# First attention in column tiles: scores of 32 tokens each, values written already transposed

## The chip, the cores and the metric

The kernel runs on one core of one Trainium2 chip. The metric is the device time of one execution in microseconds (us). The five engines named below are TensorE (PE in the rows; PEld is its loading of the stationary operand), VectorE (DVE), ScalarE (ACT), GpSimd (POOL) and SyncE (SP).

## The reference

The program is two layers on 2048 tokens of 256 features: a tokeniser, a first linear attention, a first mixture of experts, a second linear attention and a second mixture of experts. The change touches the first attention alone. Cut to what matters there:

```python
h = tokeniser(x)                       # 2048 tokens in groups of 16, 256 features
x = layernorm(h)
Q = elu(x @ Wq.T + bq) + 1             # 16 heads of 16 features
K = elu(x @ Wk.T + bk) + 1
V = x @ Wv.T + bv
KV = einsum('bshd,bshe->bhde', K, V)   # sums over the 16 tokens of a group
Z = 1 / (einsum('bshd,bhd->bsh', Q, K.sum(1)) + 1e-6)
out = einsum('bshd,bhde,bsh->bshe', Q, KV, Z)
h = h + out.reshape(b, s, 256) @ Wo.T + bo
```

The kernel computes this with the order of the products turned round: scores of every pair of tokens of a group, then scores times values, then a division by the sum of the scores.

## The kernel before

The stages run one behind the other, with all engines meeting between them, so what this stage gains or loses, the program gains or loses. The stage is `stage_attention0`. It goes through 16 tiles of 128 tokens (eight groups of 16). Everything is float32. Each engine runs its own list of instructions in order; semaphores tie the lists together. A pass p (function `passes`, passes 0 to 17) works on several tiles at once: p projects tile p, while tiles p-1 and p-2 are further on.

- TensorE, per tile: `tokens` turns the normalised tile (two transposes); `project` makes queries and keys with features on the partitions (8 matmuls, L741) and values with tokens on the partitions (2 matmuls, L746); `scores` makes, for each of 16 heads, a 128x128 matrix of scores of all pairs of the tile's tokens (L754); `values` multiplies each by the head's 16 values and a column of ones, so that the 17th column is the denominator (L764); `turned` transposes the result (L771); `combine` multiplies by Wo (L778). Scores and values go in four groups of four heads, interleaved by hand with `turned`, `combine` and the next tile's `tokens`.
- VectorE: layer norm (`centre`, L634), bias and minimum (`features_in`, L826, L830, L833), the feature map's last step (`features_out`, keys L838 and queries L840), the mask that keeps pairs of one group (`masked`, L847, four times a tile), denominators and division (`normed`, L856 to L858), and the addition to h with the new moments (`residual`, L867, L869, L609).
- ScalarE: three copies or functions a tile: `take_xT` (L702), the exponential (L706), `take_yT` (L711).
- GpSimd: `spread` (L689) multiplies the keys by a mask for each of the eight heads of a 128-feature half, so that a matmul over 128 partitions sums one head alone (`kh`). Before the first tile it writes the masks and the ones.

A float32 matmul shows as two weight loads and two matmul records in the profile.

Of the kernel before, what the change touches and what calls it, by code (L numbers as in the profile page):

```python
# [14 lines left out]
P = 128  # L15
# [623 lines left out]
def stage_attention0(K, weights):  # L639
# [8 lines left out]
    VW = D0 + 1  # L648
    with ExitStack() as ctx:
# [3 lines left out]
        same = sb("a_same", [P, 4, P])  # L653
        head = sb("a_head", [P, HC])
        xn = sb("a_xn", [P, 2, D])
# [5 lines left out]
        kh = sb("a_kh", [P, 2, DC * HC, P])  # L661
        v = sb("a_v", [P, 2, H0, VW])
        sc = sb("a_sc", [P, 2, 4, P])
        den = sb("a_den", [P, 2, H0])
        rden = sb("a_rden", [P, 2, H0])
        y = sb("a_y", [P, 2, D])
        yT = sb("a_yT", [P, 2, D])
        ps = lambda name: ctx.enter_context(nc.psum_tensor(name, [P, 512], F32))
        ps_x, ps_qk, ps_v, ps_o, ps_yT, ps_w = (ps("a_ps_" + n) for n in ("x", "qk", "v", "o", "yT", "w"))
        ps_s = [ps(f"a_ps_s{b}") for b in range(2)]  # L670
        loaded, masks, ones_set = weights.loaded, K.sem("a_masks"), K.sem("a_ones_set")
        norm = norm_sems(K, "a")
        names = ("xn_ready xT_ps xT_ready qk_ps v_ps qk_ready low_in low_ready q_ready k_ready kh_ready v_ready "
                 "s_ps s_ready o_ps o_read y_ready yT_ps yT_ready w_ps h_ready moved steps").split()
# [3 lines left out]
        @block.gpsimd  # L678
        def _(pool):
            batch_mask(pool, same, NPOS, masks, causal=False)  # L680
            head_mask(pool, head, HC, D0, masks, 3)
            pool.memset(v[:, :, :, D0:VW], 1.0).then_inc(ones_set, 1)

            def spread(a):

                pool.wait_ge(S["k_ready"], a.t + 1)
                wait(pool, S["s_ps"], (a.t - 1) * 4)
                for c in range(DC):
                    last = pool.tensor_tensor(out=kh[:, a.b, c * HC:(c + 1) * HC, :],  # L689
                                              in0=k[:, a.b, c:c + 1, :].broadcast_to([P, HC, P]),  # L690
                                              in1=head[:, :].rearrange("p (h a) -> p h a", a=1).broadcast_to([P, HC, P]), op=ALU.mult)
                last.then_inc(S["kh_ready"], 1)
            over(pool, 0, NT, spread)

        @block.scalar
        def _(act):
            root_norm(K, act, norm)

            def take_xT(a):
                act.wait_ge(S["xT_ps"], a.t + 1)  # L700
                wait(act, S["v_ps"], a.t - 1)
                act.activation(xT[:, a.b, :], ps_x[:, 0:D], ACT.Copy).then_inc(S["xT_ready"], 1)  # L702

            def exps(a):
# [3 lines left out]
            def take_yT(a):  # L708
                act.wait_ge(S["yT_ps"], a.t + 1)
                wait(act, S["w_ps"], a.t - 1)  # L710
                act.activation(yT[:, a.b, :], ps_yT[:, 0:D], ACT.Copy).then_inc(S["yT_ready"], 1)  # L711

            def step(p):
                if has(p, -2):
                    take_yT(p.at(-2))
                if has(p, 0):
                    exps(p)
                if has(p, 1):
                    take_xT(p.at(1))
            take_xT(tile(0))  # L720
            passes(act, step)

        @block.tensor
        def _(pe):
# [9 lines left out]
            def project(a):  # L734
# [8 lines left out]
                last.then_inc(S["qk_ps"], 1)  # L743
                wait(pe, S["v_ready"], a.t)
# [4 lines left out]
            def scores(a, g):  # L749
                n = a.t * 4 + g  # L750
                wait(pe, S["s_ready"], n - 1)
                for j in range(4):
                    hd = g * 4 + j
                    last = pe.matmul(ps_s[g % 2][:, j * P:(j + 1) * P], kh[:, a.b, hd, :], q[:, a.b, hd // HC, :], start=True, stop=True)  # L754
                last.then_inc(S["s_ps"], 1)

            def values(a, g):
                n = a.t * 4 + g
                pe.wait_ge(S["s_ready"], n + 1)
                if g == 0:  # L760
                    wait(pe, S["o_read"], a.t)
                for j in range(4):
                    hd = g * 4 + j
                    last = pe.matmul(ps_o[:, hd * VW:(hd + 1) * VW], sc[:, g % 2, j, :], v[:, a.b, hd, :], start=True, stop=True)  # L764
                last.then_inc(S["o_ps"], 1)

            def turned(a):
                pe.wait_ge(S["y_ready"], a.t + 1)
                wait(pe, S["yT_ready"], a.t)
                for c in range(DC):  # L770
                    last = pe.transpose(ps_yT[:, c * P:(c + 1) * P], y[:, a.b, c * P:(c + 1) * P], K.ident[:, :])  # L771
                last.then_inc(S["yT_ps"], 1)

            def combine(a):
                pe.wait_ge(S["yT_ready"], a.t + 1)
# [5 lines left out]
            def step(p):  # L781
                a = p.at(-1)
                if has(p, 0):
                    project(p)
                if has(p, -1):
                    pe.wait_ge(S["kh_ready"], a.t + 1)
                    pe.wait_ge(S["q_ready"], a.t + 1)
                    pe.wait_ge(S["v_ready"], a.t + 1)
                    scores(a, 0)
                if has(p, -2):  # L790
                    turned(p.at(-2))
                if has(p, -1):
                    scores(a, 1)
                    values(a, 0)
                if has(p, -2):
                    combine(p.at(-2))
                if has(p, -1):
                    scores(a, 2)
                    values(a, 1)
                    scores(a, 3)  # L800
                    values(a, 2)
                if has(p, 1):
                    tokens(p.at(1))
                if has(p, -1):
                    values(a, 3)
# [4 lines left out]
        def _(dve):  # L810
# [4 lines left out]
            dve.wait_ge(ones_set, 1)  # L815
# [5 lines left out]
            def features_in(a):  # L821

                dve.wait_ge(S["qk_ps"], a.t + 1)
                wait(dve, S["s_ps"], (a.t - 1) * 4)
                wait(dve, S["kh_ready"], a.t - 1)
# [5 lines left out]
                dve.wait_ge(S["v_ps"], a.t + 1)  # L831
                wait(dve, S["o_ps"], (a.t - 1) * 4)
                dve.tensor_tensor(out=v[:, a.b, :, 0:D0], in0=ps_v[:, 0:D].rearrange("p (h e) -> p h e", h=H0),  # L833
                                  in1=bv[:, :].rearrange("p (h e) -> p h e", h=H0), op=ALU.add).then_inc(S["v_ready"], 1)

            def features_out(a):
                dve.wait_ge(S["low_ready"], a.t + 1)
                dve.scalar_tensor_tensor(out=k[:, a.b, :, :], in0=qk[:, a.b, 2:4, :], scalar=0.0, in1=low[:, a.b, 2:4, :],  # L838
                                         op0=ALU.max, op1=ALU.add).then_inc(S["k_ready"], 1)
                dve.scalar_tensor_tensor(out=q[:, a.b, :, :], in0=qk[:, a.b, 0:2, :], scalar=0.0, in1=low[:, a.b, 0:2, :],  # L840
                                         op0=ALU.max, op1=ALU.add).then_inc(S["q_ready"], 1)

            def masked(a, g):
                n = a.t * 4 + g
                dve.wait_ge(S["s_ps"], n + 1)
                wait(dve, S["o_ps"], n - 1)
                dve.tensor_tensor(out=sc[:, g % 2, :, :], in0=ps_s[g % 2][:, :].rearrange("p (j m) -> p j m", j=4),  # L847
                                  in1=same[:, :, :], op=ALU.mult).then_inc(S["s_ready"], 1)

            def normed(a):  # L850

                chain.start(a.t * 2)
                dve.wait_ge(S["o_ps"], a.t * 4 + 4)
                wait(dve, S["yT_ps"], a.t - 1)
                o = ps_o[:, 0:H0 * VW].rearrange("p (h e) -> p h e", h=H0)
                chain.done(dve.tensor_scalar(out=den[:, a.b, :], in0=o[:, :, D0], scalar1=1e-6, scalar2=None, op0=ALU.add))  # L856
                chain.done(dve.reciprocal(rden[:, a.b, :], den[:, a.b, :]))
                dve.tensor_tensor(out=y[:, a.b, :].rearrange("p (h e) -> p h e", h=H0), in0=o[:, :, 0:D0],  # L858
                                  in1=rden[:, a.b, :].rearrange("p (h a) -> p h a", a=1).broadcast_to([P, H0, D0]),
                                  op=ALU.mult).then_inc(S["y_ready"], 1)  # L860
                dve.wait_ge(S["y_ready"], a.t + 1)
                dve.sem_inc(S["o_read"], 1)
# [9 lines left out]
            def step(p):  # L872
                a = p.at(-1)
# [4 lines left out]
                if has(p, -1):  # L878
                    masked(a, 0)
# [6 lines left out]
                if has(p, -1):  # L886
                    masked(a, 2)
                    masked(a, 3)
                    normed(a)
            centre(tile(0))  # L890
            passes(dve, step)


def batch_mask(pool, m, width, sem, causal):

    pool.memset(m[:, :, :], 1.0).then_inc(sem, 1)
# [5 lines left out]
                       pattern=[[0, 4], [-width, G], [0, width]], channel_multiplier=1).then_inc(sem, 1)  # L902
# [3 lines left out]
                       pattern=[[0, 4], [width, G], [1 if causal else 0, width]], channel_multiplier=-1).then_inc(sem, 1)  # L906
# [1598 lines left out]
```

## Time and profile before

| | |
|---|---|
| runs of the kernel before | 1688.7, 1688.79, 1692.04 us (median 1688.79) |
| the profiled execution | 1691.95 us, its span 1690.2 us |
| PE / DVE / ACT / POOL busy in the span | 86% / 67% / 44% / 45% |
| mean granted TensorE clock | 0.943 of full speed |
| the first attention | from about 341 to 533.5 us of the span |

The busy shares are means over seven stages with different limits; a stage is read in its own window. A row of the timeline gives the start, then the duration of a merged group of instructions of one engine, its line, operation and tiles, how many there were (xN), and in brackets how long the engine had been idle and what released it.

### The profile page before, as it was taken

Reading aid. Unit: us, or ns where it says so; the run is one execution under the profiler, and the core shown is the slowest. Engines: PE = TensorE matmul, PEld = TensorE weight load, DVE = VectorE, ACT = ScalarE, POOL = GpSimd, SP = SyncE. Lnnn points to the kernel's source line nnn. Section 1 sums busy time; section 2 is a strip of 40 time slices with the busy share of each in tenths; the row PEclk is TensorE's granted clock in tenths of the full one; section 3 lists DMA queues with packets and bytes.
Section 4 is the critical chain, followed back from the end, with each engine's and each line's share of the span. In section 5 each row is a group of like instructions: output and inputs, shape, how many; then the busy total and the mean of one; then the engine's idle time right before and its main releaser. Section 6 shows DMA issues by size and latency. Waiting matters only on the chain. (4 is left out here: it accounts for less than half of the span.)

```text
span 1690.2 us, 28938 instructions
## 1 busy us (share of the span) xinstructions
PE 1460.3 (86%) x9639; PEld 1163.9 (69%) x9639; DVE 1131.1 (67%) x2363; ACT 746.4 (44%) x1351; POOL 765.8 (45%) x424
## 2 busy tenths in 40 slices
PE   3998898979998887765889888888768999999997
PEld 2887777879997554442667666676756677777775
DVE  7999992766664369885877877777536354444445
ACT  3666665511111236562434334343243366666661
POOL 0000000233331039983545354544242769999980
PEclk9999999989997798977999999999958999999999
DMA  4233330000000212437000000000011355565534
GB/s 202 105 145 149 131 130 0 0 1 1 0 0 18 86 42 100 139 84 146 1 1 1 0 0 0 0 0 1 0 52 40 137 217 196 208 225 205 194 137 162
DMA packets 53475, 137.59 MB, mean 81 GB/s; under 512 B 13568, under 2 KB 38496, under 8 KB 47264
## 3 DMA queue, kind: packets, MB, share of 16 engines
q1 hardware_dynamic: 49664, 126.45, 21.7%
q0 software_dynamic: 3744, 10.29, 1.7%
q8 instruction: 37, 0.61, 0.1%
q14 instruction: 30, 0.25, 0.0%
HBM read 118.15 MB, written 18.58 MB: 81 GB/s over the span
## 5 line engine op out<-in xcount | busy, mean ns | idle before, releaser
L2143 PE MATMUL g_u<-g_xg,w_b 128*128 128x256 bf16 x1518 | 172.5, 275 | 1.2 <-POOL w_b L1233 1.2
L1639 POOL TENSOR_TENSOR b_fold<-b_feat 128x1024 f32<-128x1024 f32 x32 | 75.1, 2347 | 215.0 <-ACT b_feat L1679 215.0
L2143 PEld LDWEIGHTS g_u<-g_xg,w_b 128*128 128x128 bf16 x1518 | 147.9, 99 | 22.2 <-POOL w_b L1233 1.4
L2155 PE MATMUL g_d<-w_b,g_hb 128*128 128x256 bf16 x1116 | 162.5, 275 | 0.0
L447 PE MATMUL ps_mean<-x,diag 128*128 128x256 f32 x512 | 119.7, 394 | 45.7 <-ACT diag L406 45.7
L2319 DVE TENSOR_TENSOR g_hf<-g_silu,g_u 128x256 f32<-128x256 f32 x186 | 75.8, 420 | 119.3 <-ACT g_silu L2260 119.0
L1753 PE MATMUL b_ps_f<-wb,b_xb 128*128 128x512 bf16 x576 | 140.2, 391 | 12.6 <-POOL b_xb L1651 10.3
L447 PEld LDWEIGHTS ps_mean<-x,diag 128*128 128x128 f32 x512 | 99.8, 197 | 64.9 <-ACT diag L406 45.9
L2155 PEld LDWEIGHTS g_d<-w_b,g_hb 128*128 128x128 bf16 x1116 | 94.5, 97 | 64.4 <-issue 39.1
L1395 POOL TENSOR_TENSOR h<-h,e_rnd 128x512 f32<-128x512 f32 x64 | 133.3, 2118 | 8.2 <-ACT e_rnd L1451 8.0
L1233 POOL TENSOR_TENSOR w_b<-w_f,w_b 128x2816 bf16<-128x2816 f32 x24 | 132.7, 5528 | 5.5 <-ACT w_b L1218 5.5
L1693 ACT ACTIVATE b_fT<-b_ps_t 128x512 f32<-128x512 f32 x128 | 69.1, 592 | 146.1 <-PE b_ps_t L1764 146.1
L1645 POOL TENSOR_TENSOR b_feat<-b_feat,b_frec 128x2048 f32<-128x2048 f32 x32 | 130.7, 4086 | 0.0
L497 POOL TENSOR_TENSOR shift<-shift,pos 128x256 f32<-128x256 f32 x1 | 0.7, 724 | 276.3 <-SPq L473 276.3
L455 PE MATMUL ps_var<-x,diag 128*128 128x256 f32 x512 | 113.2, 379 | 1.7 <-ACT x L411 1.7
L689 POOL TENSOR_TENSOR a_kh<-a_k,a_head 128x1024 f32<-128x1024 f32 x32 | 63.3, 1997 | 109.9 <-DVE a_k L838 109.9
L2260 ACT ACTIVATE g_silu<-g_u 128x256 f32<-128x256 f32 x186 | 67.4, 376 | 99.2 <-PE g_u L2143 87.6
L455 PEld LDWEIGHTS ps_var<-x,diag 128*128 128x128 f32 x512 | 97.2, 190 | 15.3 <-ACT x L411 2.1
L1753 PEld LDWEIGHTS b_ps_f<-wb,b_xb 128*128 128x128 bf16 x576 | 57.4, 100 | 71.7 <-POOL b_xb L1651 11.1
L1679 ACT ACTIVATE b_feat<-b_feat 128x2048 f32<-128x2048 f32 x32 | 61.2, 1912 | 86.9 <-DVE b_feat L1873 86.9
L354 DVE CUSTOM_DVE_ANT_0 prod<-x,wproj 128x256 f32<-128x256 f32 x256 | 89.7, 420 | 10.2 <-DMA x<-in_x 10.0
L2323 DVE TENSOR_TENSOR g_hb<-g_hf,g_hb 128x1280 bf16<-128x1280 f32 x31 | 49.5, 1595 | 69.3 <-ACT g_hb L2268 69.3
(258 smaller groups left out, 3368.6 us busy)
## 6 DMA issues: line engine op xcount, KB each, us to landing
w_f<-in_f_up SPq DMA_DIRECT2D x24, 1408.0 KB
x<-in_x SPq DMA_DIRECT2D x16, 2048.0 KB, 7.7
w_f<-in_f_down SPq DMA_DIRECT2D x24, 640.0 KB
e_grow<-gates SPq DMA_DIRECT2D x8, 1024.0 KB, 4.7
g_xr<-slots SPq DMA_DIRECT2D x23, 260.0 KB, 6.9
slots<-zero SPq DMA_DIRECT2D x1, 5888.0 KB, 23.1
w_f<-expert_outputs SPq DMA_DIRECT2D x8, 512.0 KB, 8.2
e_wu_f<-in_f_up SPq DMA_DIRECT2D x8, 352.0 KB, 5.3
```

What stands on the lines that cost most here:

```text
L354: last = dve.tensor_tensor_reduce(out=prod[:, k, :], in0=x[:, a.k, k * D:(k + 1) * D], in1=wproj[:, :], scale=1.0, scalar=0.0, op0=ALU.mul ...
L447: last = pe.matmul(ps_mean[a.b][:, 0:D], diag[:, a.k, k * P:(k + 1) * P], x[:, a.k, k * D:(k + 1) * D], start=(k == 0), stop=(k == BLK - 1))
L455: last = pe.matmul(ps_var[a.b][:, 0:D], diag[:, a.k, k * P:(k + 1) * P], x[:, a.k, k * D:(k + 1) * D], start=(k == 0), stop=(k == BLK - 1))
L1233: pool.tensor_tensor(out=b[:, slot, 1, 0:up], in0=f[:, s, 0:up], in1=b[:, slot, 0, 0:up], op=ALU.subtract).then_inc(self.low_up, 1)
L1395: pool.tensor_tensor(out=hs, in0=hs, in1=rnd[:, (n.k * NO + j) % 4, :], op=ALU.add).then_inc(S["added"], 1)
L1639: pool.tensor_tensor(out=fold[:, j, :, :], in0=f[:, :, 0:half], in1=f[:, :, half:F1], op=ALU.add).then_inc(S["folded"], 1)
L1645: pool.tensor_tensor(out=f, in0=f, in1=frec[:, s, :].rearrange("p (h a) -> p h a", a=1).broadcast_to([P, 2 * H1, F1]), op=ALU.mult).then_i ...
L1693: act.activation(fT[:, g % 2, j, :, :], ps_t[b][:, :].rearrange("p (h m) -> p h m", h=HG), ACT.Copy).then_inc(S["t_read"], 1)
L1753: last = pe.matmul(out[:, cols], xb[:, a.b, xh, c * P:(c + 1) * P], wb[:, wh, j, c, cols], start=(i == 0), stop=(i == len(parts) - 1))
L2143: last = pe.matmul(ps_u[bank][:, half * SB:(half + 1) * SB], wb[:, slot, wh, w0:w0 + P], x(xh, kc), start=(i == 0), stop=(i == len(parts) ...
L2155: last = pe.matmul(ps_d[n.b][:, a * D:(a + 1) * D], hb[0:w, n.b, hh, c, a * P:(a + 1) * P], wb[0:w, slot, wh, w0:w0 + D], start=(i == 0), ...
L2319: dve.tensor_tensor(out=hf[0:w, n.b, c, :], in0=silu[0:w, c % 2, :], in1=other, op=ALU.mult).then_inc(S["hf_ready"], 1)
```

## The change

Scores. The 128 queries and keys of a tile are cut into four parts of 32 tokens. The queries, no longer the keys, are spread by the head mask (`qh`). For each half of the features and each part g, one matmul has the 32 keys of the part as its stationary operand, on column tile g of the array (`tile_position=(0, g*32)`), and the part's 32 queries of all eight heads as 256 moving columns. So a tile has 8 score matmuls in the place of 16, and only the pairs within each part of 32 are made.

Masking. The scores of 32 x 16 heads x 32 lie on 128 partitions. They have to be put on the diagonal blocks of `sc`, which is set to zero once. VectorE does the first part with one product (`nearby`), ScalarE the other three with six scaled copies (`far`: part times group of 16).

Values. The result is wanted with features on the partitions. For each pair of heads, a matmul has the 128x32 block of one head's values with zeros for the other head as its stationary operand and that head's 128x128 `sc` as moving operand; two such matmuls add up. The same is done with a block of ones, which gives the denominators spread over the features. In all 32 matmuls of 128 columns, on four column tiles, in the place of 16. The division is now of 128x256 by 128x256 (`den`, `rden`), and its result is `yT`: the transposes L771 and the copy L711 go.

Order. Values run one pass later than before, `residual` too; TensorE's pass is queries and keys of p, scores of p-1, values of p-2, values' projection of p, tokens of p+1, combine of p-2. `nearby` and `normed` follow `features_out` on VectorE. Before the first tile GpSimd clears `v`, `ones` and both buffers of `sc`, and VectorE and ScalarE wait for it.

```diff
             batch_mask(pool, same, NPOS, masks, causal=False)
             head_mask(pool, head, HC, D0, masks, 3)
-            pool.memset(v[:, :, :, D0:VW], 1.0).then_inc(ones_set, 1)
+            pool.memset(v[:, :, :, :], 0.0)
+            pool.memset(ones[:, :, :], 0.0).then_inc(blank_set, 1)
+            pool.wait_ge(blank_set, 1)
+            for s in range(2):
+                pool.memset(ones[:, s, s * D0:(s + 1) * D0], 1.0)
+            for b in range(2):
+                last = pool.memset(sc[:, b, :, :], 0.0)
+            last.then_inc(blank_set, 1)
...
-                pool.wait_ge(S["k_ready"], a.t + 1)
+                pool.wait_ge(S["q_ready"], a.t + 1)
...
+            def far(a):
+                act.wait_ge(S["s_ps"], a.t + 1)
+                wait(act, S["o_ps"], a.t - 1)
+                for g in range(1, Q):
+                    rows = slice(g * W, (g + 1) * W)
+                    for s in range(2):
+                        last = act.activation(sc[rows, a.b, :, g * W + s * NPOS:g * W + (s + 1) * NPOS],
+                                              ps_s[a.b][rows, :].rearrange("p (h m) -> p h m", h=H0)[:, :, s * NPOS:(s + 1) * NPOS],
+                                              ACT.Copy, scale=near[rows, s * NPOS:s * NPOS + 1])
+                last.then_inc(S["s_far"], 1)
             def step(p):
-                if has(p, -2):
-                    take_yT(p.at(-2))
                 if has(p, 0):
                     exps(p)
+                if has(p, -1):
+                    far(p.at(-1))
                 if has(p, 1):
                     take_xT(p.at(1))
...
-            def scores(a, g):
...
+            def scores(a):
+                pe.wait_ge(S["k_ready"], a.t + 1)
+                pe.wait_ge(S["qh_ready"], a.t + 1)
+                wait(pe, S["s_near"], a.t - 1)
+                wait(pe, S["s_far"], a.t - 1)
+                for c in range(DC):
+                    for g in range(Q):
+                        cols = slice(g * W, (g + 1) * W)
+                        last = pe.matmul(ps_s[a.b][cols, c * HC * W:(c + 1) * HC * W], k[:, a.b, c, cols],
+                                         qh[:, a.b, c * HC:(c + 1) * HC, cols], start=True, stop=True, tile_position=(0, g * W))
                 last.then_inc(S["s_ps"], 1)
-            def values(a, g):
...
+            def values(a):
+                pe.wait_ge(S["s_near"], a.t + 1)
+                pe.wait_ge(S["s_far"], a.t + 1)
+                pe.wait_ge(S["v_ready"], a.t + 1)
+                wait(pe, S["y_ready"], a.t)
+                for c in range(DC):
+                    for what in range(2):
+                        for s in range(2):
+                            for g in range(Q):
+                                hd = c * HC + 2 * g + s
+                                last = pe.matmul(ps_o[g * W:(g + 1) * W, (what * DC + c) * P:(what * DC + c + 1) * P],
+                                                 ones[:, s, :] if what else v[:, a.b, hd, :], sc[:, a.b, hd, :],
+                                                 start=(s == 0), stop=(s == 1), tile_position=(0, g * W))
                 last.then_inc(S["o_ps"], 1)
             def step(p):
                 if has(p, 0):
-                    project(p)
+                    project_qk(p)
                 if has(p, -1):
...
+                    scores(p.at(-1))
+                if has(p, -2):
+                    values(p.at(-2))
+                if has(p, 0):
+                    project_v(p)
+                if has(p, 1):
+                    tokens(p.at(1))
                 if has(p, -2):
                     combine(p.at(-2))
...
+            def nearby(a):
+                dve.wait_ge(S["s_ps"], a.t + 1)
+                wait(dve, S["o_ps"], a.t - 1)
+                rows = slice(0, W)
+                dve.tensor_tensor(out=sc[rows, a.b, :, rows], in0=ps_s[a.b][rows, :].rearrange("p (h m) -> p h m", h=H0),
+                                  in1=near[rows, :].rearrange("p (a m) -> p a m", a=1).broadcast_to([W, H0, W]),
+                                  op=ALU.mult).then_inc(S["s_near"], 1)
             def normed(a):
                 chain.start(a.t * 2)
-                dve.wait_ge(S["o_ps"], a.t * 4 + 4)
-                wait(dve, S["yT_ps"], a.t - 1)
...
+                dve.wait_ge(S["o_ps"], a.t + 1)
+                wait(dve, S["w_ps"], a.t - 1)
+                chain.done(dve.tensor_scalar(out=den[:, a.b, :], in0=ps_o[:, D:2 * D], scalar1=1e-6, scalar2=None, op0=ALU.add))
                 chain.done(dve.reciprocal(rden[:, a.b, :], den[:, a.b, :]))
+                dve.tensor_tensor(out=yT[:, a.b, :], in0=ps_o[:, 0:D], in1=rden[:, a.b, :], op=ALU.mult).then_inc(S["y_ready"], 1)
...
             def step(p):
                 if has(p, 1):
                     centre(p.at(1))
                 if has(p, 0):
                     features_in(p)
+                if has(p, -3):
+                    residual(p.at(-3))
                 if has(p, 0):
                     features_out(p)
                 if has(p, -1):
-                    masked(a, 1)
+                    nearby(p.at(-1))
                 if has(p, -2):
-                    residual(p.at(-2))
+                    normed(p.at(-2))
+                if has(p, 0):
+                    take_v(p)
             centre(tile(0))
             passes(dve, step)
+            residual(tile(NT - 1))
```

`features_out` now makes the queries ahead of the keys, and the addition of the values' bias leaves `features_in` for `take_v`. `batch_mask` writes one 128x128 mask where it wrote four.

## Rows read from the trace of the kernel before

**Rows 1.** Busy time, clock (PEclk) and DMA of the stage's window.
```profile
341.00:533.50 192.50, 183.24 (x1472) 177.08 (x1472) 122.36 (x273) 22.28 (x50) 66.09 (x39) 0.96 0.00 1
```

**Rows 2.** Timeline of TensorE through one tile.
```profile
363.67 1.14 PE L741 MATMUL a_ps_qk<-a_xT,a_wq 128*128 128x128 f32 x8
...
365.54 1.03 PE L746 MATMUL a_ps_v<-a_wv,a_xT 128*128 128x256 f32 x4
...
368.41 0.96 PE L764 MATMUL a_ps_o<-a_v,a_sc 128*128 128x17 f32 x8
...
374.73 1.14 PE L741 MATMUL a_ps_qk<-a_xT,a_wq 128*128 128x128 f32 x8
```

**Rows 3.** Timeline: the last tile's queries, and the stage's last instruction.
```profile
507.94 1.14 PE L741 MATMUL a_ps_qk<-a_xT,a_wq 128*128 128x128 f32 x8
...
533.07 0.43 DVE L609 BATCH_NORM_STATS2 moments<-h 128x6 f32<-128x256 f32 x1
```

**Rows 4.** Timeline of all engines through one tile.
```profile
441.38 1.14 PE L741 MATMUL a_ps_qk<-a_xT,a_wq 128*128 128x128 f32 x8
...
443.61 0.69 DVE L826 TENSOR_TENSOR a_qk<-a_ps_qk,a_bqk 128x512 f32<-128x512 f32 x1 [0.21 <-PE a_ps_qk L741]
...
444.34 0.43 DVE L830 TENSOR_SCALAR a_low<-a_qk 128x512 f32<-128x512 f32 x1
...
445.70 0.62 ACT L706 ACTIVATE a_low<-a_low 128x512 f32<-128x512 f32 x1
...
446.35 0.43 DVE L838 SCALAR_TENSOR_TENSOR a_k<-a_qk,a_low 128x256 f32<-128x256 f32 x1 [0.37 <-ACT a_low L706]
...
446.94 3.96 POOL L689 TENSOR_TENSOR a_kh<-a_k,a_head 128x1024 f32<-128x1024 f32 x2 [7.11 <-DVE a_k L838]
...
447.03 0.68 DVE L847 TENSOR_TENSOR a_sc<-a_ps_s,a_same 128x512 f32<-128x512 f32 x1
...
448.20 0.42 DVE L867 TENSOR_TENSOR h<-a_ps_w,h 128x256 f32 x1 [0.49 <-PE a_ps_w L778]
...
449.40 0.43 DVE L609 BATCH_NORM_STATS2 moments<-h  x1 [0.25 <-DVE h L869]
...
451.92 0.38 ACT L702 ACTIVATE a_xT<-a_ps_x 128x256 f32<-128x256 f32 x1 [5.60 <-PE a_ps_x L731]
...
453.14 0.42 DVE L858 TENSOR_TENSOR a_y<-a_ps_o,a_rden 128x256 f32<-128x256 f32 x1
```

**Rows 5.** Instructions of line 754: count, then ns min/median/max.
```profile
L754 PE MATMUL a_ps_s<-a_q,a_kh x512: 272/275/377, 356.2 to 525.6; 128*128 128x128 f32 x171
```

**Rows 6.** Timeline of TensorE in two other stages: dense matmuls.
```profile
121.39 7.07 PE L455 MATMUL ps_var<-x,diag 128*128 128x256 f32 x32
...
1362.22 0.61 PE L2130 MATMUL g_t<-g_identb,g_xr 128*128 128x128 bf16 x8
```

**Rows 7.** Groups of instructions, reciprocals of two sizes: count, busy us, mean ns.
```profile
L1882 DVE RECIPROCAL b_frec<-b_fsum 128x32 f32<-128x32 f32 x32 | 11.3, 353 | 1.1
...
L1058 DVE RECIPROCAL f_score<-f_sel 128x128 f32<-128x128 f32 x1 | 1.0, 952 | 0.0
```

**Rows 8.** Timeline at the stage's start.
```profile
344.35 0.73 DVE L634 TENSOR_SCALAR a_xn<-h,mv,rstd 128x256 f32<-128x256 f32 x2 [1.35 <-POOL a_v L682]
...
352.38 1.99 DVE L634 TENSOR_SCALAR a_xn<-h,mv,rstd 128x256 f32<-128x256 f32 x1
```

**Rows 9.** Groups of instructions on GpSimd: a large memset.
```profile
L245 POOL MEMSET b_kk<- 128x2048 f32 x1 | 1.8, 1804 | 52.2 <-POOLq L1252 52.2
```

**Rows 10.** Windows of 4 us: busy time of the engines, clock, DMA.
```profile
128.00:132.00 4.00, 2.53 (x13) 1.89 (x12) 4.00 (x2) 2.16 (x9) 0.00 (x0) 1.00 0.61 188
528.00:532.00 4.00, 2.76 (x6) 1.46 (x6) 0.67 (x2) 0.38 (x1) 0.00 (x0) 0.52 0.00 0
```

**Rows 11.** Timeline of the second attention: GpSimd's product, VectorE's reciprocal under it.
```profile
813.46 3.63 POOL L1645 TENSOR_TENSOR b_feat<-b_feat,b_frec 128x2048 f32<-128x2048 f32 x1
...
814.80 0.35 DVE L1882 RECIPROCAL b_frec<-b_fsum 128x32 f32<-128x32 f32 x1
```

More of the change, by code:

```diff
@@ L647, in stage_attention0 @@
     HC = P // D0
-    VW = D0 + 1
+    Q = 4
+    W = P // Q
     with ExitStack() as ctx:
@@ L652, in stage_attention0 @@
         bqk, bv, bo = weights.bqk, weights.bv, weights.bo
-        same = sb("a_same", [P, 4, P])
+        same = sb("a_same", [P, 1, P])
+        near = sb("a_near", [P, W])
         head = sb("a_head", [P, HC])
+        ones = sb("a_ones", [P, 2, W])
         xn = sb("a_xn", [P, 2, D])
@@ L765, in values, with combine @@
                 last.then_inc(S["o_ps"], 1)
-            def turned(a):
+            def combine(a):
                 pe.wait_ge(S["y_ready"], a.t + 1)
[L769 to L775, printed above, removed]
                 wait(pe, S["h_ready"], a.t)
@@ L814, in _ @@
             dve.wait_ge(masks, 6)
-            dve.wait_ge(ones_set, 1)
+            dve.tensor_reduce(out=near[:, :], in_=same[:, 0, :].rearrange("p (g m) -> p m g", g=Q), axis=AX, op=ALU.add).then_inc(near_set, 1)
+            dve.wait_ge(near_set, 1)
+            dve.wait_ge(blank_set, 2)
             def centre(a):
@@ L823, in features_in @@
                 dve.wait_ge(S["qk_ps"], a.t + 1)
-                wait(dve, S["s_ps"], (a.t - 1) * 4)
-                wait(dve, S["kh_ready"], a.t - 1)
+                wait(dve, S["s_ps"], a.t - 1)
+                wait(dve, S["qh_ready"], a.t - 1)
                 dve.tensor_tensor(out=qk[:, a.b, :, :], in0=ps_qk[:, :].rearrange("p (c m) -> p c m", c=4),
@@ L843, in masked, with take_v @@
[L843 to L848, printed above, removed]
+            def take_v(a):
+                dve.wait_ge(S["v_ps"], a.t + 1)
+                wait(dve, S["o_ps"], a.t - 1)
+                split = lambda m: m.rearrange("p (h s e) -> p h s e", s=2, e=D0)
+                dve.tensor_tensor(out=v[:, a.b, :, :].rearrange("p (h s) (w e) -> p h (s w) e", s=2, w=2)[:, :, 0::3, :],
+                                  in0=split(ps_v[:, 0:D]), in1=split(bv[:, :]), op=ALU.add).then_inc(S["v_ready"], 1)
@@ L882, in step @@
                 if has(p, -1):
-                    masked(a, 1)
+                    nearby(p.at(-1))
                 if has(p, -2):
-                    residual(p.at(-2))
[L886 to L889, printed above, removed]
+                    normed(p.at(-2))
+                if has(p, 0):
+                    take_v(p)
             centre(tile(0))
             passes(dve, step)
+            residual(tile(NT - 1))
 def batch_mask(pool, m, width, sem, causal):
+    n = m.shape[1]
     pool.memset(m[:, :, :], 1.0).then_inc(sem, 1)
```

89 lines of the change are left out of this document (22 added, 67 removed).

## The prediction

> **What bounds the kernel now.** I read the window of the stage first, then its timeline, engine by engine. The stage lies alone between two meetings of all engines, so its length adds to the program one for one. TensorE is busy for 183 of its 192.5 us, at full clock but for the edges [rows 1]. One tile follows another after 374.73 - 363.67 = 11.06 us [rows 2], and in between TensorE never pauses: the tile time is the sum of TensorE's work. Of that sum the 16 heads of scores and 16 of values are two thirds. A float32 matmul leaves two records (512 for 16 heads x 16 tiles [rows 5]), and eight records of the values take 0.96 us although only 17 columns stream [rows 2]: the load of 128 weight columns sets their pace, 0.11 us a record, not the columns. VectorE, ScalarE and GpSimd wait for TensorE. Behind the last tile's queries (507.94) the stage needs another 25.6 us (to 533.5) to drain [rows 3].
>
> **What the change takes away.** Per tile: 16 score matmuls, 16 value matmuls, two transposes, ScalarE's copy of the result, three of four masked products on VectorE. TensorE falls out of its gapless stream, so the question is what loop sets the tile time instead. TensorE's list is in order: combine(p-2) comes last in pass p, ahead of the next tile's queries, and waits for the division of p-2, which waits for the values of p-2, which run in the same pass. So the loop is: queries and keys, scores, values, division, combine, and again queries and keys. What stands beside the division on TensorE (projection of values 0.86, tokens some 0.25) is hidden in it.
>
> **The terms of that loop.**
> - Queries and keys, as now: 365.54 - 363.67 = 1.87 us [rows 2].
> - Scores: 8 matmuls of 256 columns, 16 records. Dense float32 records of 256 columns follow each other after (7.07 - 0.38)/31 = 0.216 us [rows 6]. How far four column tiles run beside each other no row shows. Ends: one at a time 16 x 0.216 = 3.46; four at a time 0.86. I take two at a time, 1.73, for a reason in the program: the two records of one float32 matmul use the same column tile, so the second must follow the first; if TensorE starts records in their order, the next tile's first record gets in only beside the second one of this.
> - Values: 32 matmuls of 128 columns, 64 records at half of 0.216. One at a time 6.91, two 3.46, four 1.73. The closest pairs of load and matmul in the trace follow after (0.61 - 0.22)/7 = 0.056 us [rows 6], and 64 x 0.056 = 3.58. I take 3.58, nearest to that row.
> - Going into and out of column tiles: no row. Ends: nothing, and two full tails of (0.275 - 0.112) = 0.33 [rows 5]. I take 0.1.
> - From the last record's start to VectorE: its tail, 0.2.
> - Division: the denominators' addition, 128x256 out of PSUM, costs like L858's, 0.42 [rows 4]. The reciprocal was of 16 columns and is now of 256: the two sizes in the trace give (952 - 353)/96 = 6.24 ns a column, so 952 + 128 x 6.24 = 1.75 us [rows 7]. The product 0.42. Hand-overs of 0.04 each: 2.71 in all. GpSimd's 4 us product now runs at this time. A tensor_scalar of VectorE was stretched to 1.99 us under such a product [rows 8], a reciprocal was not [rows 11]; I take no stretch, the other end is 2 us.
> - Combine: 0.05 to start and four records of 256 columns, 0.86 [rows 6].
>
> Sum: 1.87 + 1.73 + 3.58 + 0.1 + 0.2 + 2.71 + 0.05 + 0.86 = 11.10 us, against 11.06. The half of the score and value work that goes comes back as the wait for a division that used to lie under other heads.
>
> **What else could be late.** VectorE: queries arrive 2.23 us after their start [rows 4]; bias 0.73, minimum 0.43, residual (449.40 + 0.43 - 448.20) = 1.63, queries and keys 0.8, `nearby` 0.68 as L847 [rows 4]. It is through at 6.5, while values end at 7.5: hidden here by 1 us, and it would be the bound were TensorE's part that much shorter. The exponential (0.62) lies beside the residual. ScalarE's six copies, at 0.38 as L702 [rows 4], are 2.3 us and needed a pass later. GpSimd starts at about 5.4 (queries ready) and ends 4 us later [rows 4], 3.5 us ahead of the next scores.
>
> **Both ends of the stage.** Start: VectorE's first instruction waits for GpSimd's memsets. Before, that was 1.35 us [rows 8]; two buffers of 2048 columns at 1.80 [rows 9] and `v` at about 0.9 are added, a smaller mask saves some 1.2: about 3.5 us later. But pass 1 has no values any more, and the third tile's queries come at about 363.1 to 364.1, where they now come at 363.67: I take nothing (ends -0.5 and +3.5). Last passes: pass 15 takes 11.1; pass 16 scores, values, division and combine 9.2; pass 17 values, division, combine and residual, 3.58 + 0.1 + 0.2 + 2.71 + 0.05 + 0.86 + 0.3 + 1.63 = 9.4. That is 29.7 against 25.6, +4.1, since two divisions now lie bare in passes with little else. Sum: 13 tiles x 0.04 + 4.1 = +4.6 us; 1691.95 + 4.6 = 1696.6 for the profiled execution, which lies 3.2 above the median of the runs; against the median, 1693.
>
> The Trainium skill ("TensorE: Matmul & The Clock Gate", Packing small matmuls) says that matmuls start and end strictly in program order, which is the condition of my "two at a time" and speaks against rival 1; by it the loop stays at 11.10 us. The same skill ("TensorEngine Tiling (Array Packing)", Overview) gives up to 4x for four tiles of 32 columns; by that the time would be the first rival's, and no row of this trace shows either. Its Key Properties say that a change of the tiling mode drains TensorE; there are two a tile, and by that rule my 0.1 would be nearer to 0.3, some 3 us more for the program.
>
> **Rivals.**
> 1. Four column tiles side by side. For it: neighbours in the list are on different tiles and different partitions of PSUM. Against: the paired records. Scores 0.9, values 1.73; then VectorE is the bound: 6.5 + 2.71 + 0.05 + 0.86 = 10.1 a tile, 13 x -0.96 = -12.5, and the drain 24.2 against 25.6: -13.8, about 1675; if all the startup fits as well, some us less.
> 2. One at a time: scores 3.46, values 6.91, sum of the loop 16.2 (13 x 5.1 = 66), drain +17.6: about 1773. For it: all float32 records in the trace follow each other strictly. Against: so they must, all use the whole array.
> 3. Weight loads not hidden. A load of 128 columns shows 0.19 us, a quarter of that for 32 is an estimate of 0.05; if each of 80 records pays 0.03 to 0.05, the loop grows by 2.4 to 4 us: about 1735. The trace has loads hidden behind whole-array matmuls only.
> 4. The clock falls in the gap. TensorE now pauses 1.8 us in each tile (2.96 of tail and division less 1.1 of other work). If queries, keys and combine then run at 1.2 GHz, 13 x 2.7 = +35: about 1728. Against: a window with 1.5 us of pause stayed at 1.00; for: after the stage's last values it stood at 0.52 [rows 10].
>
> **How the numbers follow.** Chances: forecast 0.44, rival 1 0.27, rival 2 0.12, rival 3 0.11, rival 4 0.06. 0.2% (3.4 us) is about what a measurement of this kernel can tell from no change. The forecast's own range is -4 to +13 (1685 to 1702), for the terms without a row (drain, pace of pairs, start) each move it by 3 to 4 us: of its chance 0.09 is faster, 0.17 same, 0.18 slower. Rival 1 is faster (0.25; 0.02 same); the others are slower. Together faster 0.34, same 0.19, slower 0.47. The range 1670 to 1735 leaves out rival 2 and the tails of 1 and 3.
>
> **What will show it.** The tile time between queries of L741's successor: 11.1 (forecast), 10.1 (rival 1), 16 (rival 2). Score records for one tile: 1.7 us from first to last, values 3.6. The reciprocal: 1.75 us, and combine released by it in each tile. The clock at 1.00 in the middle of the stage. The forecast is wrong if combine doesn't wait for the division, or if scores and values together take less than 4.3 us (VectorE sets the tile time) or more than 6.

## The result and the profile after

The change makes the kernel faster by 0.6%: 1681.62 us (median of six runs, 1678.16 to 1683.59) against 1690.53 (six runs, 1688.7 to 1694.28), a ratio of 0.9942 with a 95% interval of 0.9926 to 0.9959. The time lies within the wide range that was given (1670 to 1735, which was drawn to hold the first rival too) and outside the forecast's own (1685 to 1702). The forecast (1693, slower or no change likelier than faster) was wrong, and it was wrong in the pace of scores and values. The profiled execution took 1681.01 us, its span 1679.3.

First the stage as a whole, which answers to [rows 1]: a window from the stage's first instruction to its last. The columns are the window, its length, the busy time of PE, PEld, DVE, ACT and POOL, the granted clock, the DMA share and GB/s.

```profile
339.70:520.10 180.40, 126.72 (x1696) 102.95 (x1696) 114.08 (x226) 57.38 (x130) 67.37 (x44) 0.88 0.00 1
```

TensorE has gone from 183 busy us to 127, and the stage from 192.5 us to 180.4. So the stage gave back 12 us of the 56 that TensorE was spared: now it waits. The other thing to see is the clock, 0.88 where it was 0.96. What it waits for stands in the list of waits (of the same stage: waiting instruction, what it waited for, total us, times, longest):

```profile
PE a_ps_w L802 <- DVE a_yT L876: 40.7, 16, 2.8
```

That is `combine` waiting for the division, once in each of the 16 tiles. Next, TensorE's timeline through a little more than two tiles, as [rows 2] were for one:

```profile
431.88 1.13 PE L802 MATMUL a_ps_w<-a_wo,a_yT 128*128 128x256 f32 x4 [2.66 <-DVE a_yT L876]
432.85 1.05 PE L759 MATMUL a_ps_qk<-a_xT,a_wq 128*128 128x128 f32 x8
433.74 1.06 PE L759 MATMUL a_ps_qk<-a_xT,a_wk 128*128 128x128 f32 x8
434.73 1.07 PE L778 MATMUL a_ps_s<-a_qh,a_k 128*32 128x256 f32 x16
435.61 0.62 PE L793 MATMUL a_ps_o<-a_sc,a_v 128*32 128x128 f32 x16
...
436.92 0.62 PE L793 MATMUL a_ps_o<-a_sc,a_ones 128*32 128x128 f32 x16
437.47 1.13 PE L766 MATMUL a_ps_v<-a_wv,a_xT 128*128 128x256 f32 x4
438.44 0.38 PE L749 MATMUL a_ps_x<-ident,a_xn 128*128 128x128 f32 x2
441.33 2.07 PE L802 MATMUL a_ps_w<-a_wo,a_yT 128*128 128x256 f32 x4 [2.51 <-DVE a_yT L876]
443.20 1.58 PE L759 MATMUL a_ps_qk<-a_xT,a_wq 128*128 128x128 f32 x8
...
452.36 1.13 PE L802 MATMUL a_ps_w<-a_wo,a_yT 128*128 128x256 f32 x4 [2.66 <-DVE a_yT L876]
```

Read the starts. Scores take 435.61 - 434.73 = 0.88 us, values 437.47 - 435.61 = 1.86 us. They are close to what the prediction gave as the end "four at a time" (0.86 and 1.73). Read then the three starts of `combine`: 441.33 - 431.88 = 9.45 us, 452.36 - 441.33 = 11.03 us. Tiles come in two lengths, and in the longer one `combine` takes 2.07 us where it took 1.13, and the queries behind it 1.58 where they took 1.05. That is the clock, here in windows of 4 us as in [rows 10]; the first of them ends on a `combine` at full clock, the second holds the slow one:

```profile
428.00:432.00 4.00, 1.34 (x7) 0.95 (x8) 3.93 (x7) 2.10 (x6) 3.52 (x2) 1.00 0.00 0
440.00:444.00 4.00, 2.67 (x8) 2.30 (x9) 1.99 (x4) 0.00 (x0) 1.72 (x1) 0.61 0.00 0
```

VectorE through the first of these tiles (with [rows 4] for before):

```profile
434.83 0.69 DVE L840 TENSOR_TENSOR a_qk<-a_ps_qk,a_bqk 128x512 f32<-128x512 f32 x1 [2.35 <-PE a_ps_qk L759]
...
438.03 0.67 DVE L865 TENSOR_TENSOR a_sc<-a_ps_s,a_near 32x512 f32<-32x512 f32 x1
438.63 0.40 DVE L874 TENSOR_SCALAR a_den<-a_ps_o 128x256 f32<-128x256 f32 x1
439.06 1.75 DVE L875 RECIPROCAL a_rden<-a_den 128x256 f32<-128x256 f32 x1
440.85 0.42 DVE L876 TENSOR_TENSOR a_yT<-a_ps_o,a_rden 128x256 f32<-128x256 f32 x1
```

From 434.83 to the end of the division VectorE works practically without a pause, and the values (all started by 437.47) wait for it: the denominators' addition begins at 438.63, straight behind `nearby`. The loop of a tile now runs from `combine` through the queries to VectorE, and through VectorE's list back to `combine`: 0.97 us to the queries, 1.98 until VectorE has them, 3.80 of other work on VectorE, 2.70 of division, together 9.45 us at full clock. Scores and values lie beside it.

The two ends, as [rows 3] and [rows 8]: the third and the last tile's queries, the stage's last instruction, and GpSimd's first, from which the start is counted.

```profile
339.86 0.20 POOL L909 MEMSET a_same<- 128x128 f32 x1 [1.31 <-POOLq L473]
...
346.28 0.74 DVE L634 TENSOR_SCALAR a_xn<-h,mv,rstd 128x256 f32<-128x256 f32 x2 [4.18 <-POOL a_sc L690]
...
362.63 1.16 PE L759 MATMUL a_ps_qk<-a_xT,a_wq 128*128 128x128 f32 x8 [0.57 <-ACT a_xT L711]
...
494.04 1.05 PE L759 MATMUL a_ps_qk<-a_xT,a_wq 128*128 128x128 f32 x8
...
519.61 0.43 DVE L609 BATCH_NORM_STATS2 moments<-h 128x6 f32<-128x256 f32 x1
```

Thirteen tiles take 494.04 - 362.63 = 131.41 us, 10.11 each, against 11.10 before (507.94 - 363.67, over 13): -12.9 us. The drain takes 520.04 - 494.04 = 26.0 us against 25.6: +0.4. The start, from GpSimd's first instruction to the third tile's queries, takes 22.77 us; before it was 22.50, from this row of the kernel before:

```profile
341.17 0.52 POOL L896 MEMSET a_same<- 128x512 f32 x1 [1.31 <-POOLq L473]
```

Together -12.2 us, against -10.9 between the two profiled executions. The rest lies outside the stage: there the profiled executions of the ten kernels of this document take between 1496.5 and 1500.2 us, though nothing was changed there.

### The profile page after: what moved, and what is told of

It is laid out like the page before. It is cut to its first block and busy times, and to the rows that moved or that the text cites. A ratio compares the mean times of both kernels' runs of the same rounds, so it can differ in the third digit from the quotient of the medians.

```text
span 1679.3 us, 29291 instructions
## 1 busy us (share of the span) xinstructions
PE 1404.3 (84%) x9863; PEld 1091.5 (65%) x9863; DVE 1124.6 (67%) x2316; ACT 782.3 (47%) x1431; POOL 766.3 (46%) x429
## 5 line engine op out<-in xcount | busy, mean ns | idle before, releaser
L698 POOL TENSOR_TENSOR a_qh<-a_q,a_head 128x1024 f32<-128x1024 f32 x32 | 61.4, 1938 | 95.3 <-DVE a_q L848 95.3
L354 DVE CUSTOM_DVE_ANT_0 prod<-x,wproj 128x256 f32<-128x256 f32 x256 | 89.7, 420 | 10.1 <-DMA x<-in_x 9.9
```

What stands on the lines that cost most here:

```text
L354: last = dve.tensor_tensor_reduce(out=prod[:, k, :], in0=x[:, a.k, k * D:(k + 1) * D], in1=wproj[:, :], scale=1.0, scalar=0.0, op0=ALU.mul ...
```

## The experiments

The theory from these rows (A): the four column tiles work side by side, so scores and values are short and VectorE's list sets the tile; the clock falls in the wait for the division and costs some 11 us. The rivals: (B) the overlap hangs on this order of the list, where neighbours are on different tiles, and "two at a time" would come back in another order; (C) nothing works side by side, and values are shorter only because a load of 32 columns is shorter. Each kernel was timed beside the kernel before, and every ratio is to that.

**Four records in a row on one column tile.** Scores and values of the same part are put next to each other, so that four records in a row meet on one column tile:

```diff
-                for c in range(DC):
-                    for g in range(Q):          # scores
+                for g in range(Q):
+                    for c in range(DC):
-                        for s in range(2):
-                            for g in range(Q):  # values
+                        for g in range(Q):
+                            for s in range(2):
```

> The same matmuls in another order: scores with the half inside the part, values with the head of a pair inside the part, so that four records in a row (two matmuls) are on one column tile. Theory A (a record whose column tile is busy doesn't hold up records behind it that are for other tiles): score records of a tile still 0.7 to 0.9 us from first to last start, value records 1.7 us, time within 5 us of the changed kernel. Rival B (records start in the order of the list; the four-way overlap comes from neighbours in the list being on different tiles): of four records in a row only the last overlaps the next tile's first, so scores 12 x 0.216 = 2.6 us and values 48 x 0.108 = 5.2 us; the loop grows by about 5 us a tile, the program by 60 to 80 us.

Measured: 1681.42 us, ratio 0.9946 (0.9926 to 0.9965), as the changed kernel. TensorE's timeline of this kernel has scores of 0.89 us (436.30 to 437.19) and values of 1.93 us (437.19 to 439.12):

```profile
436.30 1.09 PE L778 MATMUL a_ps_s<-a_qh,a_k 128*32 128x256 f32 x16
437.19 0.66 PE L793 MATMUL a_ps_o<-a_sc,a_v 128*32 128x128 f32 x16
...
439.12 1.13 PE L766 MATMUL a_ps_v<-a_wv,a_xT 128*128 128x256 f32 x4
```

So a busy column tile does not hold up the list: four records for one tile are taken in, and the next tile's start beside them. B fell in this form.

**Sixteen in a row, and all on one tile.** To find where the overlap ends, the values' loop over parts was put outermost (16 records in a row for each column tile); and to try C, all value matmuls were put on column tile 0, same sizes, same count, the two of a pair of heads next to each other (the other 96 rows of the result are left out and stay at one).

```diff
-                for c in range(DC):             # sixteen in a row
-                    for what in range(2):
-                        for s in range(2):
-                            for g in range(Q):
+                for g in range(Q):
+                    for c in range(DC):
+                        for what in range(2):
+                            for s in range(2):
...
-  ps_o[g * W:(g + 1) * W, ...], ..., tile_position=(0, g * W))    # one tile
+  ps_o[0:W, ...], ..., tile_position=(0, 0))
```

> The changed kernel with the values' matmuls in the order of their column tiles: all eight matmuls (16 records) of one tile, then the next tile's. Theory A (records of a busy tile don't hold up those of others, as far ahead as these 64 records go): value records still 1.7 us from first to last start, time as the changed kernel's. Theory A with a short reach (between 4 and 16 records): the tiles overlap only where one's run passes into the next's, values between 2.5 and 6.9 us, tile time 0.8 to 5 us longer, the program 10 to 75 us longer.

> All value matmuls on column tile 0 (the result's other 96 rows are left out, set to one before the first tile), same number, same sizes. Theory: the gain on TensorE is that four tiles run side by side; on one tile the 64 records follow each other at 0.108 us, so values take 6.9 us, the loop grows by 5.2 us a tile less what the lost clock costs now (0.7), the program by 60 to 80 us to 1740 or 1760. Rival: the gain is the shorter weight load alone (32 columns for 128) and the tiles' number is of no account: values stay at 1.7 us, and the time at the changed kernel's.

Measured: 1722.17 us, ratio 1.0182 (1.0155 to 1.0209), with sixteen in a row, and 1742.16, 1.0300 (1.0273 to 1.0328), on one tile. TensorE's timeline of the first, where one column tile's sixteen end and the next one's begin (`a_v` and `a_ones` tell the records apart: each part begins with `a_v` and ends with `a_ones`):

```profile
442.39 0.60 PE L793 MATMUL a_ps_o<-a_sc,a_v 128*32 128x128 f32 x4
442.83 0.60 PE L793 MATMUL a_ps_o<-a_sc,a_ones 128*32 128x128 f32 x4
443.26 0.60 PE L793 MATMUL a_ps_o<-a_sc,a_v 128*32 128x128 f32 x4
443.70 0.27 PE L793 MATMUL a_ps_o<-a_sc,a_ones 128*32 128x128 f32 x1
443.71 0.30 PE L793 MATMUL a_ps_o<-a_sc,a_v 128*32 128x128 f32 x1
443.81 0.27 PE L793 MATMUL a_ps_o<-a_sc,a_ones 128*32 128x128 f32 x1
443.84 0.27 PE L793 MATMUL a_ps_o<-a_sc,a_v 128*32 128x128 f32 x1
...
448.25 1.13 PE L766 MATMUL a_ps_v<-a_wv,a_xT 128*128 128x256 f32 x4
```

Twelve records of the first tile run alone, one each 0.109 us (442.39 to 443.70). The last four run beside the first four of the next tile, in pairs. So the next tile starts when four records of one column tile are left: B is right about an order, at sixteen in a row, and wrong at two or four. Orders between four and sixteen were not tried. And on one tile (timeline of TensorE):

```profile
435.35 1.91 PE L793 MATMUL a_ps_o<-a_sc,a_v 128*32 128x128 f32 x16
...
442.43 1.13 PE L766 MATMUL a_ps_v<-a_wv,a_xT 128*128 128x256 f32 x4
```

That is 7.08 us for 64 records where four tiles take 1.86: a factor of 3.8. C fell, since the stationary operands are as narrow here.

**The gap filled.** Five matmuls into a bank of their own stand ahead of `combine`, so that TensorE has work while it would wait:

```diff
+            def keep_warm():
+                for c in range(5):
+                    pe.matmul(ps_d[:, 0:D], K.ident[:, :], wo[:, c % 2, :], start=True, stop=True)
...
             def combine(a):
+                keep_warm()
                 pe.wait_ge(S["y_ready"], a.t + 1)
```

> Adds five float32 matmuls of 256 columns (identity by rows of Wo, into a bank that nothing reads) ahead of the wait for the division, 2.16 us of TensorE work in a gap of 2.5 to 2.7 us. Theory: every second gap lets the clock fall to 1.2 GHz, which makes combine and queries 1.5 us longer in that tile; with the gap filled all tiles take the 9.45 us of the full-clock ones, so 13 x 0.7 = 8 to 10 us less than the changed kernel: about 1672. Rival: the alternation of 9.45 and 11.0 us has another cause (buffers in pairs): tile times stay, and the time is the changed kernel's or up to 3 us more.

Measured: 1670.9 us, ratio 0.9884 (0.9868 to 0.9901), 10.7 us less than the changed kernel, for work that no one needs. In its timeline no `combine` takes longer than 1.13 us, and in the middle of the stage tiles take 9.45 and 9.60 us (the 0.15 between them was not tracked):

```profile
411.23 1.13 PE L808 MATMUL a_ps_w<-a_wo,a_yT 128*128 128x256 f32 x4 [0.50 <-DVE a_yT L882]
420.68 1.13 PE L808 MATMUL a_ps_w<-a_wo,a_yT 128*128 128x256 f32 x4 [0.35 <-DVE a_yT L882]
430.28 1.13 PE L808 MATMUL a_ps_w<-a_wo,a_yT 128*128 128x256 f32 x4 [0.50 <-DVE a_yT L882]
```

The middle of the stage, from the fourth tile's queries to the last one's, stood at a clock of 0.92 in the changed kernel (first row) and stands at 1.00 here (second row):

```profile
371.50:494.00 122.50, 91.82 (x1273) 76.41 (x1272) 80.71 (x155) 41.93 (x96) 45.89 (x24) 0.92 0.00 1
374.00:488.00 114.00, 109.25 (x1394) 90.94 (x1393) 80.70 (x155) 41.84 (x96) 45.88 (x24) 1.00 0.00 1
```

So the fall of the clock in the gap costs the changed kernel some 10 us: 10.7 by the medians, 9.4 by the stage in the two profiled executions (180.2 us and 170.8 from GpSimd's first instruction to the stage's last). That is a little more than the change brought.

**The reciprocal left out.** A 16-column addition stands in its place, and the product is taken with the denominators:

```diff
-                chain.done(dve.reciprocal(rden[:, a.b, :], den[:, a.b, :]))
-                dve.tensor_tensor(out=yT[:, a.b, :], in0=ps_o[:, 0:D], in1=rden[:, a.b, :], op=ALU.mult).then_inc(S["y_ready"], 1)
+                chain.done(dve.tensor_scalar(out=rden[:, a.b, 0:D0], in0=den[:, a.b, 0:D0], scalar1=1e-6, scalar2=None, op0=ALU.add))
+                dve.tensor_tensor(out=yT[:, a.b, :], in0=ps_o[:, 0:D], in1=den[:, a.b, :], op=ALU.mult).then_inc(S["y_ready"], 1)
```

> Leaves the reciprocal of 128x256 out (the product is with the denominators themselves; a 16-column addition stands in its place, so the output is not the reference's). Theory: the division lies on the loop, so the loop shrinks by 1.75 - 0.15 = 1.6 us to about 7.8, and with a gap of 1.0 us the clock stays at full speed in all tiles: 13 x 2.3 = 30 us less in the middle and 5 more in the last passes, about 1648. Rival: VectorE's or ScalarE's other work sets the tile time already: tiles stay at 9.4 us or more and the program within 10 us of the changed kernel.

Measured: 1652.75 us, ratio 0.9776 (0.9756 to 0.9796), tiles of 8.53 and 8.68 us in turn (the second from the two starts below, 421.37 - 412.69):

```profile
412.69 1.13 PE L802 MATMUL a_ps_w<-a_wo,a_yT 128*128 128x256 f32 x4 [1.58 <-DVE a_yT L876]
...
421.37 1.13 PE L802 MATMUL a_ps_w<-a_wo,a_yT 128*128 128x256 f32 x4 [1.74 <-DVE a_yT L876]
```

The division is on the loop: that is shown. The size was missed, 0.92 us a tile against the kernel with the filled gap (9.45 and 9.60) where 1.6 was expected, because the little addition that took the reciprocal's place is not little. The last row is the same addition in the last tile but one, where GpSimd has nothing left to do:

```profile
419.59 0.40 DVE L874 TENSOR_SCALAR a_den<-a_ps_o 128x256 f32<-128x256 f32 x1
420.02 0.83 DVE L875 TENSOR_SCALAR a_rden<-a_den 128x16 f32<-128x16 f32 x1
420.89 0.42 DVE L876 TENSOR_TENSOR a_yT<-a_ps_o,a_den 128x256 f32<-128x256 f32 x1
...
485.92 0.17 DVE L875 TENSOR_SCALAR a_rden<-a_den 128x16 f32<-128x16 f32 x1
```

Sixteen columns from SBUF to SBUF take 0.83 us under GpSimd's product and 0.17 without it, while 256 columns out of PSUM, just ahead of it and under the same product, take 0.40. The clock stayed full at pauses of 1.5 to 1.7 us, so this kernel's gain over the changed kernel holds the 10.7 us of the clock too. Against the kernel with the filled gap, which keeps the full clock as well, it is 18 us.

**`combine` a pass later.** If the wait for the division sets the tile, a `combine` that comes one pass later, behind the next tile's values, should find its operand ready:

```diff
                 if has(p, -2):
                     values(p.at(-2))
+                if has(p, -3):
+                    combine(p.at(-3))
                 if has(p, 0):
                     project_v(p)
...
-                if has(p, -2):
-                    combine(p.at(-2))
...
-                if has(p, -3):
-                    residual(p.at(-3))
+                if has(p, -4):
+                    residual(p.at(-4))
```

> Moves combine one pass later on TensorE (combine of p-3 behind the values of p-2) and the residual with it (p-4), nothing else. Theory: the wait for the division at the end of each pass is what TensorE's gap is; with it gone VectorE's own work is the bound, some 7.8 us (0.41 + 0.73 + 0.43 + 1.28 + 0.8 + 0.67 + 2.6 + 0.41, and small waits), the clock stays up, and 13 tiles save 2.2 us each while the end of the stage grows by some 3 us: about 1655. Rival: scores, waiting for GpSimd's product (4 us behind the queries), become the new wait: tile time 9 us or more, 1668 or more.

Measured: 1642.36 us, ratio 0.9726 (0.9707 to 0.9745), 39 us below the changed kernel and better than expected; some 10 of it are the clock, which stays full here too. In TensorE's timeline tiles take 7.41 and 7.57 us in turn (437.29 - 429.72 = 7.57), `combine` no longer waits in the middle of the stage, and the only wait left there is half a microsecond for the copy of the next tokens:

```profile
429.72 1.16 PE L759 MATMUL a_ps_qk<-a_xT,a_wq 128*128 128x128 f32 x8 [0.47 <-ACT a_xT L711]
...
434.53 1.13 PE L802 MATMUL a_ps_w<-a_wo,a_yT 128*128 128x256 f32 x4
...
437.29 1.16 PE L759 MATMUL a_ps_qk<-a_xT,a_wq 128*128 128x128 f32 x8 [0.55 <-ACT a_xT L711]
```

**Two steps further.** On top of it, the waits for the cleared buffers were put where the buffers are first used (in the first tile's `far` and in VectorE's first write of `v`) in place of the head of the lists; and on top of that ScalarE copied all four parts, so that VectorE was rid of `nearby`, and `tokens` went ahead of `combine`.

```diff
-            act.wait_ge(blank_set, 2)           # early start; the same for dve
             take_xT(tile(0))
...
             def far(a):
+                if isinstance(a.t, int) and a.t == 0:
+                    act.wait_ge(blank_set, 2)
...
-                for g in range(1, Q):           # masks on ScalarE, on top
+                for g in range(Q):
```

> Combine one pass later, as in e4_combine_later, and the waits for the cleared buffers moved from the stage's start to their first users. Theory: the first tile starts 4.2 us sooner and nothing behind it is late, since GpSimd is through with clearing before the first queries come: 3 to 4 us less than e4_combine_later, about 1639. Rival: the third tile's queries wait for the first product of GpSimd anyway: no change against e4_combine_later, 1642.

> v1_early_start, and ScalarE copies all four parts of the scores (eight copies, VectorE's masked product goes), and the next tile's transposes ahead of combine. Theory: with combine out of the loop VectorE's list (7.4 us a tile) is the bound; without the product of 0.67 it is 6.8, about TensorE's own sum of 6.7: tiles of 6.9 us, 13 x 0.6 = 8 us less than v1_early_start, about 1631. Rival: the path queries, GpSimd's product (4 us), scores now takes over, or ScalarE's copies come too late for the values: tiles stay at 7.4 us, 1639 or more.

Measured: 1640.11 us, ratio 0.9690 (0.9666 to 0.9713), with the early start, which can't be told from `combine` a pass later alone, since the intervals overlap. In the two profiled executions the stage itself takes 141.9 us with the early start and 143.5 without. With it the first queries come 4.1 us after GpSimd's first instruction of the stage, without it 8.2 us. But behind a pause of 2.22 us ahead of the first scores the clock falls, the third tile's queries take 2.08 us in place of 1.16, and part of the gain goes back. Without the early start the same pause of 2.22 us left those queries at 1.16. (This is the longest of the four executions; whether the clock falls there in the others is open.)

```profile
343.84 2.08 PE L760 MATMUL a_ps_qk<-a_xT,a_wq 128*128 128x128 f32 x8 [0.53 <-ACT a_xT L711]
...
358.22 2.08 PE L760 MATMUL a_ps_qk<-a_xT,a_wq 128*128 128x128 f32 x8 [0.90 <-ACT a_xT L711]
366.84 1.16 PE L760 MATMUL a_ps_qk<-a_xT,a_wq 128*128 128x128 f32 x8 [0.71 <-ACT a_xT L711]
```

With ScalarE's eight copies the time was 1642.79 us, 0.9710 (0.9690 to 0.9731): nothing won, and the stage of the profiled execution takes 144.7 us. The copies stand ahead of the copy of the tokens in ScalarE's list, and TensorE's wait for that is now 0.70 and 0.86 us in turn, where it was 0.47 and 0.55:

```profile
411.61 3.32 ACT L726 ACTIVATE a_sc<-a_ps_s,a_near 32x256 f32<-32x256 f32 x8
...
414.95 0.38 ACT L711 ACTIVATE a_xT<-a_ps_x 128x256 f32<-128x256 f32 x1
...
415.39 1.16 PE L760 MATMUL a_ps_qk<-a_xT,a_wq 128*128 128x128 f32 x8 [0.86 <-ACT a_xT L711]
```

## Why the prediction was wrong, step by step

- **What bounds the kernel, and what falls away:** right. TensorE went from a stream without gaps into waiting, and the division releases `combine` in all 16 tiles.
- **Scores and values "two at a time": the step that failed.** The forecast was 1.73 and 3.58 us, and 0.88 and 1.86 us were measured. The reason in the prediction was that the second record of a float32 matmul must wait for the first on its column tile, and that the list stands still meanwhile. The first half holds (on one tile the records follow each other at 0.11 us), the second doesn't: with four records in a row on one tile the time stayed, and in the run with sixteen in a row the next tile's records start while four of the one before are left, so the second records wait in no one's way. The row taken for the values, 0.056 us between pairs of load and matmul [rows 6], was of bf16 on the whole array and says nothing of column tiles. Terms worth 2.6 us a tile were wrong, but only some of that reached the time: with short values the loop goes through VectorE's list, as rival 1 had it.
- **Rival 1 (10.1 us a tile, 1675)** was the mechanism. Its 10.1 us agrees with the mean of 10.11 by luck. At full clock the tile is 9.45: VectorE is through with its other work 5.78 us after the queries' start, not 6.5 (it has the queries 0.25 sooner, and its instructions up to `nearby` take 0.47 less than by their rows of before). The clock puts 0.66 us back.
- **Division:** forecast 2.71 us, measured 2.70; the reciprocal of 256 columns 1.75 both times, so the slope from two sizes [rows 7] carried. GpSimd's product did not stretch it, as [rows 11] had it: in the last tile, where there is no product, it took 1.75 too.
- **Into and out of column tiles:** forecast 0.1 us. The scores start 0.99 us after the keys, which take 0.90 in the kernel before, where whole-array work follows them (375.70 to 376.60), and the values' projection 0.55 us after the last group of value records, where the groups ahead took 0.44: 0.1 each, 0.2 together, and beside the loop.
- **Rival 4, the clock,** had a chance of 0.06 and was half right. It falls, but in every second gap, and costs 1.58 us there, not 2.7 in each; filling the gap brings 10.7 us. The forecast had weighed a pause of 1.5 us at full clock [rows 10]; the pauses of the middle tiles are 2.4 to 2.7 us, but for a first one of 1.8. The pauses of 1.5 to 1.7 us in the run without the reciprocal left the clock full, so the row was right for its length and didn't reach to these.
- **Drain:** forecast 29.7 us, measured 26.0, for the same failed term stood in each of the last passes. Rival 1 had 24.2; two of the last three `combine` run at half clock, and with the gap filled the drain is 23.5.
- **Start:** forecast nothing, measured +0.3 us, within -0.5 to +3.5. VectorE's wait for the memsets grew from 1.35 to 4.18 us, and the pass without values absorbs it.
- **Weight loads (rival 3) and one at a time (rival 2):** refuted by the same 1.86 us.

Against the forecast of 1696.6 us for the profiled execution: tiles 13 x (10.11 - 11.10 - 0.04) = -13.4, drain -3.7, start +0.3, which makes 1679.8; it was 1681.01.

On the prices between which the prediction chose, the Trainium skill ("TensorE: Matmul & The Clock Gate", The mechanism) says that matmuls start and end strictly in program order. The run with sixteen in a row disagrees on the starts: at 443.71 a record of the second column tile starts ahead of one of the first tile (443.81) that precedes it in the list, and the measurement decides. The Trainium skill ("TensorEngine Tiling (Array Packing)", Theoretical Speedup) gives up to 4x for 32 columns. The runs agree with 3.8 (7.08 us on one tile against 1.86 on four).

## What to carry to other kernels

Small float32 matmuls on four column tiles ran side by side with two and with four records in a row on one tile, and mostly one after the other with sixteen. So order them in short runs, price them at about a quarter (3.8 here), and look for the bound elsewhere. When work left the gapless TensorE here, the time went to one wait in its list: before and after such a change, ask whether the instruction that waits can be put a pass later, which here was worth more (39 us, the clock's share included) than the change itself (9). A new pause of some 2.5 us on TensorE can cost twice, by itself and by the half clock that followed every second one here; where it can't be removed, it can be filled.

## What the runs showed of the hardware

- 64 value records on column tiles of 32 took 1.86 us with two in a row on one tile, 1.93 with four, 5.86 with sixteen, and 7.08 all on one tile. With sixteen, the next tile's records start when four of the one before are left.
- After pauses of 2.4 to 2.7 us the granted clock fell from 2.4 to 1.2 GHz in every second tile, though the tiles are alike. The length of the pause alone does not decide it: at 441.33 `combine` is slow behind a pause of 2.51 us, at 452.36 it is not behind 2.66. Why it is every second one was not tried.
- A VectorE tensor_scalar from SBUF to SBUF took 0.83 us for 16 columns while GpSimd's product ran, and 0.17 when it didn't; one of 256 columns out of PSUM took 0.40 under the product. A reciprocal of 256 columns from SBUF to SBUF took 1.75 us with the product and without it.
